# Diagonal score blocks masked by GpSimd, values weighed two steps at a time, and an in-place split of Q and K in a fused attention and feed-forward kernel

### What does this kernel compute?

```python
h = _layernorm(x) * (1 + ca) + sa
Q = ((h @ W_dq) @ W_uq).reshape(B, S, 16, 16)
c_kv = h @ W_dkv
K, V = ((c_kv @ W).reshape(B, S, 16, 16) for W in (W_uk, W_uv))
scores = einsum('bqhd,bkhd->bhqk', Q, K) / sqrt(16)
attn = softmax(where(causal, scores, -inf))
x = x + ga * (einsum('bhqk,bkhd->bqhd', attn, V).reshape(B, S, 256) @ W_o)
h = _layernorm(x) * (1 + cb) + sb
h1 = einsum('gmh,goh->gmo', h, W1) + b1
h2 = einsum('gmo,gho->gmh', h1, W2) + b2          # one W1, W2 for each batch
x = x + gb * h2
```

### What was edited?

The triangular blocks on the diagonal leave the max pass. Each is now a task ("diag", eight to a group of heads): TensorE writes the 128 by 128 block of four heads to the scratch bank, ScalarE copies it to SBUF (`dg`, four buffers) between its two exponentials, GpSimd masks it there, and VectorE reduces two blocks at a time; the max pass proper keeps the blocks left of the diagonal, 30 tiles to a group where there were 38. Weighing runs in even slots, for the two slots before, with three buffers of `prob` in place of two and columns of V 17 wide in place of 32. The subtraction of the split of Q and K overwrites its input, so that the order of its three operations changes; GpSimd's work is tied to slots. Some tasks have other slots.

```diff
...
@@ -52,16 +52,18 @@
     QH = S // NQ
     ROWS = 6 * DK
     VC = 32
+    VD = DK + 1
+    NB = 3
     SCALE = DK ** -0.5
     max_tiles = []
-    for qb in range(T):
-        for k0 in range(0, (qb + 1) * P, NQ):
-            w = min(NQ, (qb + 1) * P - k0)
+    for qb in range(1, T):
+        for k0 in range(0, qb * P, NQ):
+            w = min(NQ, qb * P - k0)
             fit = min(GH, NQ // w)
             for h0 in range(0, GH, fit):
-                max_tiles.append((qb, h0, fit, k0, w, k0 + w == (qb + 1) * P))
+                max_tiles.append((qb, h0, fit, k0, w))
     NMAX = len(max_tiles)
     steps = [(qh, kb) for qh in range(QH) for kb in range((qh + 1) * QB)]
@@ -86,8 +88,11 @@
     BIAS = ("bias", 0)
     ATTN_OUT, FFN = ([(name, i) for i in range(T // 2)] for name in ("attn_out", "ffn"))
     place("att", [0], V[-1:])
+    DIAG = [[("diag", g, qb) for qb in range(T)] for g in range(G + 1)]
     for g in range(1, G + 1):
-        place("pre" if g == G else "att", [g * NST - LEAD], [("max_t", g)])
+        kind = "pre" if g == G else "att"
+        place(kind, range((g - 1) * NST, (g - 1) * NST + T), DIAG[g])
+        place(kind, [g * NST - LEAD], [("max_t", g)])
     place("post", (1, 2), W12)
     place("post", (4,), [BIAS])
     place("pre", (10, 11, 13, 14), LN1_T)
@@ -95,13 +100,17 @@
     place("pre", (18, 19, 20, 22), UPS[0])
     ATTN_SLOTS = (12, 17, 23, 24)
     place("post", ATTN_SLOTS, ATTN_OUT)
-    place("pre", (26, 27, 28, 29), UPS[1])
-    place("post", (30, 31, 32, 34), LN2_T)
-    place("post", (35, 36, 37, 38), FFN)
+    place("pre", (32, 34, 35, 36), UPS[1])
+    place("post", (28, 29, 30, 31), LN2_T)
+    place("post", (37, 38, 39, 40), FFN)
+    SPLITS = (19, 20, 21, 23, 33, 35, 36, 37)
     place("pre", (43, 44, 46), V[:-1])
-    place("att", (39, 40, 41, 42), W2_T)
+    place("att", (25, 26, 27, 41), W2_T)
+    for tasks in slot_tasks:
+        tasks.sort(key=lambda entry: entry[1][0] != "diag")
     class Phase:
@@ -119,7 +128,7 @@
     def tasks_of(*kinds):
         return [task for tasks in slot_tasks for kind, task in tasks if kind in kinds]
-    PROLOGUE = LN1_T + DOWN + UPS[0] + V[:-1] + UPS[1] + [("max_t", 0)]
+    PROLOGUE = LN1_T + DOWN + UPS[0] + V[:-1] + UPS[1] + DIAG[0] + [("max_t", 0)]
     FIRST, STEADY, LAST = tasks_of("pre", "att"), tasks_of("pre", "att", "post"), tasks_of("att", "post")
     EPILOGUE = tasks_of("post")
     to_first = len(PROLOGUE)
@@ -142,16 +151,19 @@
-    price = [nh * (w + 110) if diagonal else nh * w + 110 for _, _, nh, _, w, diagonal in max_tiles]
-    VECTOR_SLOTS = [(1000, (2, 3, 4, 5)), (700, (4, 6, 7, 8, 9, 10, 25, 26, 27, 28, 29)), (1300, (40, 41))]
+    price = [nh * w + 150 for _, _, nh, _, w in max_tiles]
+    VECTOR_SLOTS = [(1000, (2, 3, 4, 5)), (700, (4, 6, 7, 8, 9, 10, 25, 26, 27, 28, 29)), (1300, (41, 42))]
     def columns(slot):
         qh, kb = steps[slot % NST]
         diagonal = kb // QB == qh
         width = NQ - (max(kb - qh * QB, 0) * P)
-        attention = GH * (width + diagonal * P) + 4 * width
+        burst = 0 if slot % 2 else sum(4 * (NQ - max(k - q * QB, 0) * P) for q, k in
+                                       (steps[(slot - 2) % NST], steps[(slot - 1) % NST]))
+        attention = GH * (width + diagonal * P) + burst
         task = {"down": 4 * KD * NQ, "up": 4 * NQ, "v": 4 * 2 * D, "w12": 4 * KO * D, "attn_out": 4 * 2 * KD * D,
                 "ffn": 4 * 2 * KD * D}
         tensor = attention + sum(task.get(entry[0], NQ) for _, entry in slot_tasks[slot % NSL])
...
@@ -224,16 +233,18 @@
         hT = sb("hT", [P, KD, S])
         cqT = sb("cqT", [P, S])
         up_f = sb("up_f", [P, 2, NQ])
-        up_r = sb("up_r", [P, NQ])
         parts = sb("parts", [P, 2, 3, S], BF16)
         qs = sb("qs", [ROWS + 3, H, S], BF16)
         ks = sb("ks", [ROWS + 3, H, S], BF16)
-        vs = sb("vs", [P, T, H, VC])
+        vs = sb("vs", [P, T, H, VD])
         mx = sb("mx", [P, 2, GH, T])
-        mx2 = sb("mx2", [P, 2, GH, T - QB])
+        mx2 = sb("mx2", [P, 2, GH, T - QB - 1])
+        mxd = sb("mxd", [P, 2, GH, T])
+        mfin = sb("mfin", [P, GH, T])
+        dg = sb("dg", [P, 4, GH, P])
         mrow = sb("mrow", [GH * T, 2, 3, P], BF16)
         mrow_r = sb("mrow_r", [GH * T, P])
-        prob = sb("prob", [P, 2, GH, NQ])
+        prob = sb("prob", [P, NB, GH, NQ])
         us = sb("us", [P, 2, S])
         uc = sb("uc", [P, KD, S])
         sums = sb("sums", [P, P])
...
-        def split(eng, ops, a, phase, t):
+        def split(eng, ops, a, phase, t, only=None):
             for w in range(2):
                 for i in range(QH):
+                    if only is not None and w * QH + i != only:
+                        continue
                     n = (t * 2 + w) * QH + i
                     p = parts[:, w, :, i * NQ:(i + 1) * NQ]
                     f = up_f[:, n % 2, :]
@@ -310,12 +325,11 @@
                     eng.wait_ge(s["parts_stored"], a * 64 + t * 32 + 32)
                     eng.wait_ge(s["scratch_taken"], taken(phase, ("up", t, w, i)))
-                    ops.tensor_tensor(up_r[:], f, p[:, 0, :], ALU.subtract).then_inc(s["split_step"], 1)
-                    ops.tensor_tensor(p[:, 1, :], f, p[:, 0, :], ALU.subtract).then_inc(s["split_step"], 1)
+                    ops.tensor_tensor(f, f, p[:, 0, :], ALU.subtract).then_inc(s["split_step"], 1)
+                    eng.wait_ge(s["split_step"], step0 + 1)
+                    ops.tensor_copy(p[:, 1, :], f).then_inc(s["split_step"], 1)
                     eng.wait_ge(s["split_step"], step0 + 2)
-                    ops.tensor_tensor(p[:, 2, :], up_r[:], p[:, 1, :], ALU.subtract)\
-                      .then_inc(s["split_step"], 1)
-                    eng.wait_ge(s["split_step"], step0 + 3)
+                    ops.tensor_tensor(p[:, 2, :], f, p[:, 1, :], ALU.subtract).then_inc(s["split_step"], 1)
         @block.sync
         def _(sp):
...
+            def diag_maximum(b, phase, task):
+                _, g, qb = task
+                d = (b * G + g) * T + qb
+                block = dg[:, d % 4, :, :]
+                pool.wait_ge(s["scratch_taken"], taken(phase, task))
+                nc.gpsimd.affine_select(out=block, in_=block, compare_op=ALU.is_ge, fill=MASKED, base=0,
+                                        pattern=[[0, GH], [-1, P]], channel_multiplier=1)\
+                  .then_inc(s["diag_masked"], 1)
...
             def iteration(b, phase, pre, post):
-                if pre:
-                    rstd_of(0, b + 1)
-                if post:
-                    normalise(b - 1)
-                if pre:
-                    split(pool, nc.gpsimd, b + 1, phase, 0)
-                if post:
-                    rstd_of(1, b - 1)
-                if pre:
-                    split(pool, nc.gpsimd, b + 1, phase, 1)
-                if post:
-                    add_bias(b - 1)
+                for slot in range(NSL):
+                    if slot == 7 and pre:
+                        rstd_of(0, b + 1)
+                    if slot == 26 and post:
+                        rstd_of(1, b - 1)
+                    if slot in SPLITS and pre:
+                        t, n = divmod(SPLITS.index(slot), 2 * QH)
+                        split(pool, nc.gpsimd, b + 1, phase, t, n)
+                    for kind, task in slot_tasks[slot]:
+                        if task[0] == "diag" and (kind == "att" or pre):
+                            diag_maximum(b, phase, task)
+                    if slot in (10, 11) and post:
+                        normalise(b - 1, slot - 10)
+                    if slot in (31, 32) and post:
+                        add_bias(b - 1, slot - 31)
...
@@ -596,13 +623,19 @@
                     _, t, w, _ = task
                     n = (t * 2 + w) * QH + i
-                    act.wait_ge(s["split_step"], batch * 24 + n * 3 + 2)
+                    act.wait_ge(s["split_step"], batch * 24 + n * 3 + 3)
                     act.wait_ge(s["parts_stored"], batch * 64 + t * 32 + 32)
                     act.wait_ge(s["scratch_ready"], phase.done(task))
                     nc.scalar.activation(up_f[:, n % 2, :], sc_, ACT.Identity)
                     nc.scalar.activation(parts[:, w, 0, i * NQ:(i + 1) * NQ], sc_, ACT.Identity)\
                       .then_inc(s["scratch_taken"], 1)
+                elif name == "diag":
+                    d = (batch * G + task[1]) * T + i
+                    if d >= 4:
+                        act.wait_ge(s["diag_max"], d - 3)
+                    take(phase, task, dg[:, d % 4, :, :].rearrange("p h k -> p (h k)"), sc_)
                 elif name == "v":
                     take(phase, task, vs[:, 2 * i:2 * i + 2, :, 0:DK],
                          sc_.rearrange("p (k h d) -> p k h d", k=2, d=DK))
...
@@ -630,21 +665,24 @@
                     act.wait_ge(s["probs_used"], step + 1)
                     for pair in range(2):
```

(139 more changed lines are left out.)

18 lines of the change are left out of this document (4 added, 14 removed).

### What did one profiled run look like?

The page is one execution under the profiler, slowest core; times in us unless marked ns, Lnnn a source line. Parts: engine busy times, 40 slices in busy tenths (PEclk is TensorE's granted clock), DMA queues, the critical chain, the costliest instruction groups (busy, mean ns, idle before and its releaser), DMA issues.

```text
span 1504.3 us, 24761 instructions
## 1 busy us (share of the span) xinstructions
PE 1315.6 (87%) x8744; PEld 647.2 (43%) x8744; DVE 1117.8 (74%) x3284; ACT 772.9 (51%) x1106; POOL 332.1 (22%) x291
## 2 busy tenths in 40 slices
PE   2579989898998999989998999989998999989965
PEld 2224334444553445444544445544454445534434
DVE  5588767878778787778777787778878687768513
ACT  1216656465545565546564565445654565555630
POOL 5300330116001350015301260013501062010103
PEclk9769989999999999999999999999999999999987
DMA  2770286506762175604864086511865057520141
GB/s 86 135 147 30 62 151 120 111 11 128 152 143 59 44 156 118 137 29 90 149 144 101 1 148 167 112 55 55 148 144 107 29 110 145 114 87 11 36 117 38
DMA packets 99468, 147.73 MB, mean 98 GB/s; under 512 B 17608, under 2 KB 53896, under 8 KB 99344
## 3 DMA queue, kind: packets, MB, share of 16 engines
q1 hardware_dynamic: 99344, 146.15, 45.5%
HBM read 102.31 MB, written 34.62 MB: 91 GB/s over the span
## 4 chain that ended last, share of the span: by engine, by line
PE 62%; DVE 26%; issue 5%; DMA 3%; POOL 1%; SPq 1%; ACT 1%; DVEq 0%; ACTq 0%; POOLq 0%
PE sm L996 15%; PE u L1029 13%; PE st L1013 11%; DVE sm L735 8%; DVE mx L739 5%; DVE xn L721 4%; PE sc L963 3%; PE sc L978 3%; PE sc L983 3%; PE sc L942 2%; PE st L1011 2%; PE sc L935 2%; DVE mx L735 2%; PE sc L939 2%; PE sc L946 2%
## 5 line engine op out<-in xcount | busy, mean ns | idle before, releaser
L633 ACT ACTIVATE prob<-st 128x1024 f32<-128x1024 f32 (+3 forms) x768 | 590.4, 813 | 431.6 <-PE st L1013 428.1
L735 DVE CUSTOM_DVE_ANT_0 sm<-sm,mask_qk 128x128 f32<-128x128 f32 (+3 forms) x1024 | 484.0, 511 | 145.1 <-PE sm L996 138.9
L996 PE MATMUL sm<-ks,qs 96*128 96x512 bf16 (+3 forms) x1536 | 457.7, 339 | 118.4 <-DVE mx L735 78.3
L1013 PE MATMUL st<-qs,ks 99*128 99x512 bf16 (+3 forms) x1536 | 414.9, 332 | 0.6 <-ACT prob L633 0.5
L739 DVE TENSOR_REDUCE mx<-sm 128x1 f32<-128x512 f32 x512 | 336.2, 686 | 55.0 <-PE sm L996 53.3
L1029 PE MATMUL u<-prob,vs 128*32 128x512 f32 (+3 forms) x3072 | 329.2, 502 | 3.0 <-ACT us L621 2.7
L996 PEld LDWEIGHTS sm<-ks,qs 96*128 96x128 bf16 x1536 | 138.4, 98 | 411.3 <-DVE mx L735 220.5
L1011 PE MATMUL st<-mask_kq,ident_b 128*128 128x128 bf16 x1024 | 209.3, 224 | 7.7 <-DMA qs<-mrow 7.7
L1013 PEld LDWEIGHTS st<-qs,ks 99*128 99x128 bf16 x1536 | 151.4, 100 | 119.7 <-issue 21.5
L524 POOL TENSOR_TENSOR rstd<-var,half 128x8 f32<-128x8 f32 x16 | 26.3, 1643 | 656.2 <-DVE var L715 656.2
L735 DVE DVE_READ_ACCUMULATOR2_ANT mx<- 128x1 f32 x1024 | 142.6, 139 | 0.0
(11 more groups left out here) (124 smaller groups left out, 1038.7 us busy)
## 6 DMA issues: line engine op xcount, KB each, us to landing
parts_scratch<-parts SPq DMA_DIRECT2D x32, 768.0 KB, 7.4
qs<-parts_scratch SPq DMA_DIRECT2D x192, 128.0 KB, 4.7
ks<-parts_scratch SPq DMA_DIRECT2D x192, 128.0 KB, 7.4
w<-L_ffn_W_dram SPq DMA_DIRECT2D x16, 1024.0 KB, 5.3
xa<-L_attn_x_dram SPq DMA_DIRECT2D x8, 1024.0 KB, 5.7
uc<-us SPq DMA_DIRECT2D x128, 64.0 KB, 2.4
w<-L_attn_x_dram SPq DMA_DIRECT2D x8, 1024.0 KB, 5.7
w<-inv_scratch SPq DMA_DIRECT2D x16, 512.0 KB
```

Source lines behind the costliest of these rows:

```text
L633: nc.scalar.activation(prob[:, n % 2, 2 * pair:2 * pair + 2, q0:NQ], st[:, pair, :, q0:NQ], ACT.Exp, scale=SCALE).then_inc(s["exped"], 1)
L735: last = nc.vector.tensor_tensor_reduce(out=scores, in0=scores, in1=mask_qk[:, NQ - w:NQ], scale=1.0, scalar=LOWEST, op0=ALU.add, op1=ALU. ...
L996: last = mm(sm[:, n % 2, j * w:(j + 1) * w], qs[0:ROWS, h, qb * P:(qb + 1) * P], ks[0:ROWS, h, k0:k0 + w], start=True, stop=True)
L1013: last = mm(st[:, pair, j, q0:NQ], ks[:, h, kb * P:(kb + 1) * P], qs[:, h, qh * NQ + q0:(qh + 1) * NQ], start=not diagonal, stop=True, ski ...
```

### How long did it take before?

| what | before |
|---|---|
| time, median of 3 runs (lowest, highest) | 1510.31 us (1508.25, 1513.42) |
| the profiled execution: its time; its span | 1506.01 us; 1504.3 us |
| busy: TensorE (PE) | 1315.6 us, 87% |
| busy: VectorE (DVE) | 1117.8 us, 74% |
| busy: ScalarE (ACT) | 772.9 us, 51% |
| busy: GpSimd (POOL) | 332.1 us, 22% |
| 580 to 760 us, one batch: busy PE, DVE, ACT, POOL | 166.04, 143.10, 102.36, 41.02 us |
| the same stretch: granted TensorE clock | 0.98 |
| chain of waits: PE, DVE, "issue" | 62%, 26%, 5% |

### What did the forecast say?

Neither engine alone was taken as the limit: TensorE, 87% busy, waited mostly for VectorE to empty the max pass's two banks, and VectorE for its matmuls. 1510 - 25 - 40 - 12 + 18 + 3 = 1453 us, range 1410 to 1500.

### What happened to the run time?

The edit cost 3.4% of the run time.

The changed kernel took 1561.32 us (1559.25 to 1564.49, 4 runs) beside 1509.28 us for the kernel before (1506.66 to 1513.42, 4 runs): ratio 1.0344, 95% interval 1.0313 to 1.0374. It is 52 us slower; the forecast was 56 us faster. The granted clock does not explain the loss: it was 0.963 in the profiled execution of the changed kernel and 0.957 in that of the kernel before.

A forecast was written before the change was run, and what follows sets the result against it.

The forecast's parts named there:

- The weighing in pairs saves 40 us, nearly all on the path: TensorE's weighing of V: each of 384 weighings has a fixed price of 0.21 us, which pairs save 192 times, 40 us.
- VectorE saves 32 to 45 us, 25 on the path: Max pass: plain reductions replace masked ones, saving VectorE about 1 us a group, 32 to 45 us; 25 on the path.
- The copies cost 18 us by waits at the scratch bank: ScalarE's 256 new diagonal copies, 154 us busy, mostly hide; TensorE's waits at the bank and second exponential cost 18 us.
- 25 - 18 - 3 = 4 us: Diagonal tasks: VectorE's 25 us gain, less 18 us for copies and 3 us for the first group's diagonals before the loop.
- GpSimd's splits off LayerNorm 2 save 12 us: LayerNorm 2 normalisations on VectorE run faster beside a quiet GpSimd; the new masks give part back, 12 us saved.
- The strongest way to the slower side: Scratch bank untaken in two steps of three, TensorE losing 0.4 us each, 100 us in all: about 1536 us; slower 0.11.

### Why was the prediction wrong?

The main cause of the loss is a price list, not one of the three things that the change is named for. The schedule deals the max tiles over slots in proportion to TensorE's columns, and the change booked all of the weighing on even slots. With that booking alone put back, bursts (the two weighings of an even slot) and all else kept, the kernel took 1524.78 us in place of 1561.32, so 36.5 of the 52 us are due to it, 27 to 33 us where single runs of the same granted clock are compared. Tiles per batch went from 83 in even and 69 in odd slots to 84 and 36, the even slots' part from 55 to 70%; with the old booking it is 67 and 53, 56%. VectorE, which empties two banks in order, got its tiles in heaps, right behind 1.9 us in which none came (1.70 us of its idle time to an even slot, 0.77 before), and TensorE then waited for it. With the old booking TensorE's idle time fell from 20.9 to 18.2 us a batch: 2.2 us less ahead of the max matmuls and 3.3 less ahead of scratch-bank work, 2.9 us more ahead of the scores. That the booking costs the time is shown; how the wait at one bank leads to that at the other is not. The experiments show the cause only with the diagonal tasks in place. Without them the bursts and their booking together cost 39.6 us (1499.60 to 1539.19), and the tiles are heaped there too, 106 to 46, but the booking alone was not put back in that kernel.

Step by step:

- **The weighing in pairs saves 40 us, nearly all on the path.** This is the step that failed; bursts and booking together cost 40.2 us instead (1521.17 us with single weighings, 1561.32 with bursts). It priced a burst by itself and left out that the schedule of other work hangs on it. The fixed price did shrink: with single weighings TensorE spends 38.0 us of a batch on them, with bursts 34.6 us, so 3.4 us, 27 us over 8 batches, where 40 were counted (0.21 us of each block was taken as lost, but part of a block's tail overlaps with what follows). And nothing of it arrives: with the tiles dealt the same way, the bursts gave 1524.78 us and single weighings 1521.17 us, intervals that overlap. TensorE's idle time rose from 15.1 to 18.2 us a batch: an odd slot without weighing has only 2.4 us of work for TensorE, and the waits ahead of scratch-bank work rose from 5.0 to 10.0 us a batch, while those for the rows of maxima and for VectorE's reductions fell.
- **VectorE saves 32 to 45 us, 25 on the path.** It saved 92 us of busy time, 65 of them on the maxima, and TensorE's idle time ended by its reductions fell from 13.5 to 4.8 us a batch. The direction was right and the size too small, in part because 14 us were taken for a group's masked reductions where 484.0 us over 32 groups make 15.1; but it was bought with the next item.
- **The copies cost 18 us by waits at the scratch bank.** A wait was foreseen, its total was not. With VectorE's gain set against it, moving the diagonal off VectorE cost 21.6 us net (1499.60 to 1521.17 with single weighings), where the forecast had a gain of 25 - 18 - 3 = 4 us. TensorE now idles 5.0 us a batch ahead of scratch-bank work with single weighings and 13.3 us in the changed kernel, 6.4 of these behind the copy of a diagonal block, where there was none to speak of. The step also took TensorE's work as unchanged because its columns are: cut into 40 max and 32 diagonal matmuls of a group where there were 48, the same columns took 40.4 us of a batch in place of 36.5. And the rows of maxima came later: with single weighings TensorE waited 6.8 us a batch for them, 2.3 us without the diagonal tasks.
- **GpSimd's splits off LayerNorm 2 save 12 us.** The mechanism is right: these normalisations took 729 ns in the mean before and 406 ns after. The split in place, the moved tasks and all other small parts together gave 9 us (1508.77 to 1499.60), by the interval 5 to 14, which the 12 us lie within.
- **The strongest way to the slower side** was named as lost time at the scratch bank, at 1536 us. It exists, and it is the smaller part: without matmuls and copies of the diagonal the kernel took 1476.75 us, 84.6 us less, of which about 61 us are the matmuls themselves. Even then TensorE's idle time only fell from 20.9 to 19.9 us a batch, since waits ahead of the max matmuls and the scores took the place of those at the scratch bank; most of the other 24 us came off the max matmuls' own time, 29.9 us a batch in place of 33.0.

The forecast's own terms add up to 1454 us, not 1453. The sum that the runs support: 1508.8 - 9.2 (rest) + 21.6 (diagonal tasks) + 3.6 (bursts, evenly dealt, within the noise) + 36.5 (the booking) = 1561.3 us.

What TensorE waited for ahead of its diagonal matmuls and their weight loads in the changed kernel (us, times):

```profile
its engine sat idle before it (us, times) until:
  ACT hT L608: 32.3, 65
  ACT parts L631: 31.1, 42
  DVE w L882: 28.9, 64
  ACT w2T L608: 21.3, 39
  issue: 18.0, 14
```

The scratch bank's holders are ScalarE's copies for other tasks as much as VectorE's: 32.3 us behind the layer norm's, 31.1 us behind the projections', 28.9 us behind VectorE's additions. Most of this is idle time of the weight loads, which overlaps other matmuls; 36.5 us stood ahead of the matmuls themselves. Each new user of a single bank waits for the one before it.

### What carries over to other kernels?

When a change moves work between slots of a schedule that other work is dealt out by, recompute the deal by hand (here the tiles per slot) and ask whether the engine that consumes it gets an even rate; a cost model in columns of one engine may be truer after the change and the schedule worse for another. A single buffer shared by many kinds of task is a queue: price a new task there by whose emptying it waits for, not by its own length. And a fixed price saved on an engine arrives only if the slots that now lack the work have something else to do.

### What did the runs show of the hardware?

The normalisations of LayerNorm 2 on VectorE, 128x256 from SBUF, took 837 ns in the mean of the stretch from 600 to 960 us while GpSimd's splits lay beside them, and 406 ns after these had been moved. The groups of that stretch, before and after:

```profile
L721 DVE TENSOR_SCALAR xn<-w,mean,rstd 128x256 f32<-128x256 f32 x16 | 12.8, 837 | 1.2 <-POOL rstd L524 1.2
```

```profile
L761 DVE TENSOR_SCALAR xn<-w,mean,rstd 128x256 f32<-128x256 f32 x16 | 5.7, 406 | 0.0
```

The Trainium skill, page "SBUF — State Buffer", section "SBUF: two separate sides", says that VectorE in a two-port mode and GpSimd take one pair of ports as an exclusive lock, and that the loser stands still for the whole instruction. These rows agree in direction, 837 ns to 406 ns. The kernel before shows the effect by itself: of its 64 normalisations of LayerNorm 2, the 28 that no GpSimd instruction overlapped took 408 ns in the mean, and the 30 that one overlapped nearly throughout took 1048 ns. Yet 7 us less on VectorE in two batches left only 9 us over the whole kernel, together with everything else in that part of the change.

Two weighings of 512 columns in one burst took 1.91 us by their records, where two single ones in the kernel before took 1.06 us each. Over a batch of mixed widths the gain, counted from each start to the next without the idle time, was 3.4 us for 24 bursts, 0.14 us each, not the 0.21 us of the forecast.
